# A graph and mixer layer on one core: the gathers of the edge walk wait for the product six steps back instead of twelve

## The chip, the core and the metric

One core of a Trainium2 chip runs the whole program in one launch. The metric is the device time of that launch in microseconds, the median of several runs. The engines are TensorE (PE, matrix products; its weight loads are listed apart as PEld), VectorE (DVE), ScalarE (ACT), GpSimd (POOL) and SyncE (SP). Each runs its own stream of instructions in order and meets the others at semaphores. TensorE's clock is granted between two levels, 1.2 and 2.4 GHz; the profile shows the granted share.

## What is computed

The input is x (6250 rows of 256 floats) and 100,000 edges (`src`, `dst`), sorted by `dst`.

```python
xn = layernorm(x)
# graph part: mean of the neighbours' rows, then a linear layer
neigh = segment_sum(xn[src], dst, 6250) / max(degree, 1)
g = relu(concat(xn, neigh) @ W + b);  g = g / norm(g)
# mixer: linear attention over all rows, 4 heads of 32
m = rmsnorm(attention(rmsnorm(xn)) @ w_out + b_out) + xn
x = x + g + m
# feed-forward: 2 of 8 experts for each row, 256 -> 1024 -> 256
x = x + mixture_of_experts(layernorm(x))
```

## The kernel before

The program has four stages. The first (to about 112 us) normalizes x, multiplies it by the neighbours' half of `W` and stores the product as `z_d` in DRAM, and makes tables of the edges. The second is **the walk** (about 112 to 1212 us). The third makes the graph part and the mixer's sum, chooses the experts and scatters the rows to them. The fourth runs the experts.

The walk goes over the edges in 832 steps, a step being up to 128 consecutive edges whose `dst` lie in one tile of 128 rows. A step has three parts on three engines:

- GpSimd gathers the 128 rows of `z_d` that the edges name (line 648, an indirect DMA of 128 rows of 1 KB) into a slot of a buffer.
- TensorE multiplies a 128 x 128 matrix of zeros and ones (which edge belongs to which row) with the gathered rows into one of four banks of PSUM (line 1664; one product is two MATMUL records in the trace).
- DVE adds the bank to the tile of sums `acc` (line 1225). DVE also builds the zero-and-one matrices, four steps at a time (line 1209).

Eight steps are a block (`STEP_BLOCK`), and there are 104 blocks, numbered from 0. The gathered rows have two halves of eight slots each: even blocks go to the tile `G`, odd blocks to a ring that the profile names `w2s_lent` (as it names much else that lies in the same memory). A block has two groups of four steps (`S_GROUP`). TensorE waits once for each group until its four gathers have landed (`g_in`), and a product also waits until DVE's add of three steps back has freed a bank (`acc_done`). Each product counts up `p_ready` by one.

GpSimd issues the gathers in the order of the steps and does nothing else in the walk. Ahead of the first gather of each group it waits for a value of `p_ready`; the other three gathers of the group follow with no wait of their own.

Between the steps the other work of the stage is written out by hand. In blocks 0 to 47 that is the keys and values of the mixer, in blocks 48 to 53 the attention's context, and from block 54 on, one tile of 128 rows to a block, the mixer's queries and output. There TensorE first makes the products with `xTs` (line 1725), which SyncE loads from DRAM for each tile (line 509), and turns the queries (line 1730) between the sixth and the seventh product, once DVE has normalized them (line 1316). In tiles 1 to 8 (numbered from 0) SyncE also loads the experts' first weights (line 519), and in tiles 9 to 40 a part of their second weights, which DVE splits in two a block later (lines 429 and 430, after its sixth add) and SyncE stores. SyncE issues all of it in one order. After tile 41 it also loads the first groups of the third stage. The third stage begins when DVE has made the last add.

Of the kernel before, what the change touches and what calls it, by code (L numbers as in the profile page):

```python
# [27 lines left out]
STEP_BLOCK = 8  # L28
S_GROUP = 4
# [45 lines left out]
def until(eng, sem, value):  # L75

    if isinstance(value, int) and value <= 0:
        return
    eng.wait_ge(sem, value)


def stand_alone(eng, passed):

    eng.sem_inc(passed, 1)
# [23 lines left out]
def build_program(nc, x, src, dst, gnn_W, gnn_b, w_qkv, mem_kv, w_out, b_out, g_out, g_pre,  # L108
                  Wr, br, ln_g, ln_b, W1, b1, W2, b2, out):
    ctx = ExitStack()  # L110
    with ctx:  # L111
# [9 lines left out]
        def sem(name):  # L121
            return ctx.enter_context(nc.semaphore(name))
# [242 lines left out]
        s = {n: sem(n) for n in names}  # L365
# [236 lines left out]
        def _(pool):  # L602
# [40 lines left out]
            for step in range(STEP_BLOCK * BLOCKS):  # L643
                half, k = step // STEP_BLOCK % 2, step % STEP_BLOCK
                if k % S_GROUP == 0:
                    until(pool, s["p_ready"], step - 2 * STEP_BLOCK + S_GROUP)
                    stand_alone(pool, s["waits_passed"])
                pool.indirect_dma_start(out=G_half[half][:, k, 0:D], out_offset=None, in_=z_d[:, :],  # L648
                                        in_offset=bass.IndirectOffsetOnAxis(ap=srcT[:, step:step + 1], axis=0)
                                        ).then_inc(g_in[half][k // S_GROUP], 16)  # L650
# [355 lines left out]
        def _(dve):  # L1006
# [206 lines left out]
            def walk(i, half, hooks={}):  # L1213
                _, places = nc.values_load_multi_w_load_instructions(
                    acc_at[0:1, ds(STEP_BLOCK * i, STEP_BLOCK)], engines=[mybir.EngineType.DVE], min_val=0, max_val=NT * PAYW,
                    skip_runtime_bounds_check_because="a count of at most NT tiles, times the width of one")
                for k in range(STEP_BLOCK):
                    step = STEP_BLOCK * i + k
                    if k % S_GROUP == 0:
                        until(dve, s["p_ready"], step - S_GROUP)  # L1220
                        build_S(2 * i + k // S_GROUP + 2, 1 - half, k // S_GROUP)
                    dve.wait_ge(s["p_ready"], step + 1)
                    until(dve, s["acc_done"], step)
                    to = acc_flat[:, ds(places[k], ACCW)]
                    dve.tensor_tensor(to, to, bank[k % 4][:, 0:ACCW], ALU.add).then_inc(s["acc_done"], 1)  # L1225
                    if k in hooks:
                        hooks[k]()
# [701 lines left out]
```

## Time and profile before

| | us |
|---|---|
| median of 3 runs | 2089.02 |
| lowest and highest of the runs | 2087.76, 2099.09 |
| profiled execution, its own time | 2098.39 |
| span of the profiled execution (first to last instruction) | 2096.5 |
| busy: PE / PEld / DVE / ACT / POOL | 1602.3 / 1321.9 / 1305.6 / 898.0 / 1183.3 |

The busy times are sums over the whole span. The stages have different limits, so a share of the span says little about one of them; the walk is best read from a stretch of it. The profiled execution is one run, 9.4 us above the median.

### The profile page before, as it was taken

Reading aid. Unit: us, or ns where it says so; the run is one execution under the profiler, and the core shown is the slowest. Engines: PE = TensorE matmul, PEld = TensorE weight load, DVE = VectorE, ACT = ScalarE, POOL = GpSimd, SP = SyncE. Lnnn points to the kernel's source line nnn. Section 1 sums busy time; section 2 is a strip of 40 time slices with the busy share of each in tenths; the row PEclk is TensorE's granted clock in tenths of the full one; section 3 lists DMA queues with packets and bytes.
Section 4 is the critical chain, followed back from the end, with each engine's and each line's share of the span. In section 5 each row is a group of like instructions: output and inputs, shape, how many; then the busy total and the mean of one; then the engine's idle time right before and its main releaser. Section 6 shows DMA issues by size and latency. Waiting matters only on the chain. (4 is left out here: it accounts for less than half of the span.)

```text
span 2096.5 us, 34874 instructions
## 1 busy us (share of the span) xinstructions
PE 1602.3 (76%) x9448; PEld 1321.9 (63%) x9449; DVE 1305.6 (62%) x3579; ACT 898.0 (43%) x1839; POOL 1183.3 (56%) x1186
## 2 busy tenths in 40 slices
PE   1956666666676767887676735559999999999997
PEld 1744454544455544444443425549999999999996
DVE  3744444554454778978786868626666666666663
ACT  2811111111110344435553457526666666666663
POOL 0167777777777777777776717733333333333333
PEclk9989888888888888999898955579999999999998
DMA  5344443434333676776777549655556555565564
GB/s 168 114 126 124 116 116 115 119 116 115 114 114 100 202 253 216 227 222 201 221 223 231 149 153 312 223 159 123 130 133 132 128 135 134 124 137 133 124 136 85
DMA packets 195562, 324.99 MB, mean 155 GB/s; under 512 B 33521, under 2 KB 139785, under 8 KB 194438
## 3 DMA queue, kind: packets, MB, share of 16 engines
q0 software_dynamic: 78912, 205.54, 37.9%
q1 hardware_dynamic: 106022, 114.92, 17.7%
q10 hardware_dynamic: 10527, 3.41, 0.8%
q8 instruction: 36, 0.59, 0.1%
q14 instruction: 65, 0.52, 0.1%
HBM read 244.30 MB, written 80.26 MB: 155 GB/s over the span
## 5 line engine op out<-in xcount | busy, mean ns | idle before, releaser
L1225 DVE TENSOR_TENSOR acc_lent<-acc_lent,bank 128x258 f32 x832 | 350.2, 421 | 346.1 <-PE bank L1664 299.0
L648 POOL DMA_INDIRECT G<-z_d,edge_tabs_lent x416 | 413.5, 994 | 173.1 <-issue 116.1
L648 POOL DMA_INDIRECT w2s_lent<-z_d,edge_tabs_lent x416 | 412.7, 992 | 134.8 <-issue 113.4
L1664 PE MATMUL bank<-w2s_lent 128*128 128x258 f32 x832 | 269.5, 452 | 120.5 <-DMA w2s_lent<-z_d,edge_tabs_lent 106.0
L1664 PE MATMUL bank<-G,S_lent 128*128 128x258 f32 x832 | 257.7, 438 | 119.3 <-DMA G<-z_d,edge_tabs_lent 107.7
L688 POOL DMA_INDIRECT out_dram<-G,acc_lent x112 | 178.9, 1597 | 205.5 <-DVE G L1552 125.2
L1664 PEld LDWEIGHTS bank<-w2s_lent 128*128 128x128 f32 x832 | 168.6, 222 | 189.5 <-DMA w2s_lent<-z_d,edge_tabs_lent 126.8
L1531 DVE TENSOR_TENSOR acc<-w1s,acc 128x512 fp32r<-128x512 f32 x224 | 154.9, 693 | 206.0 <-ACT acc L975 186.7
L1664 PEld LDWEIGHTS bank<-G,S_lent 128*128 128x128 f32 x832 | 164.0, 216 | 182.5 <-DMA G<-z_d,edge_tabs_lent 126.8
L988 ACT ACTIVATE G<-bank,acc_lent 128x256 f32<-128x256 f32 x448 | 188.2, 471 | 196.1 <-PE bank L1847 110.5
L1868 PE MATMUL bank<-w2s,acc 128*128 x896 | 262.9, 293 | 2.1 <-DMA edge_tabs<-w2lo_d 2.1
L1845 PE MATMUL bank<-acc 128*128 128x256 f32 x896 | 257.8, 288 | 3.8 <-DVE acc L1539 3.8
L1846 PE MATMUL bank<-acc 128*128 128x256 f32 x896 | 253.3, 283 | 0.0
L1847 PE MATMUL bank<-acc 128*128 128x256 f32 x896 | 253.3, 283 | 0.0
L1870 PE MATMUL bank<-w2s,acc 128*128 x896 | 252.6, 282 | 0.0
L846 ACT ACTIVATE w1s<-bank,r 128x256 f32<-128x256 f32 x49 | 23.3, 475 | 441.4 <-PE bank L1683 441.4
L1845 PEld LDWEIGHTS bank<-acc 128*128 128x128 f32 x896 | 170.4, 190 | 4.4 <-issue 4.4
L1868 PEld LDWEIGHTS bank<-w2s,acc 128*128 128x128 f32 x896 | 171.1, 191 | 2.3 <-issue 2.3
L1847 PEld LDWEIGHTS bank<-acc 128*128 128x128 f32 x896 | 170.9, 191 | 0.0
L1846 PEld LDWEIGHTS bank<-acc 128*128 128x128 f32 x896 | 170.9, 191 | 0.0
L1870 PEld LDWEIGHTS bank<-w2s,acc 128*128 128x128 f32 x896 | 169.5, 189 | 0.0
L1572 DVE TENSOR_TENSOR acc<-G,acc 128x512 fp32r<-128x512 f32 x224 | 154.3, 689 | 8.2 <-ACT acc L998 8.2
(284 smaller groups left out, 3106.9 us busy)
## 6 DMA issues: line engine op xcount, KB each, us to landing
S<-w2lo_d POOLq DMA_DIRECT2D x56, 512.0 KB, 4.0
edge_tabs<-w2lo_d POOLq DMA_DIRECT2D x56, 512.0 KB
acc_lent<-bucket_d SPq DMA_DIRECT2D x56, 266.0 KB, 3.1
bu_d<-w2s_lent SPq DMA_DIRECT2D x98, 128.0 KB
w2s_lent<-bu_d SPq DMA_DIRECT2D x12, 768.0 KB, 10.8
w1s<-in_L_ffn_W_dram SPq DMA_DIRECT2D x8, 1024.0 KB, 6.3
w2s_lent<-in_L_ffn_W_dram SPq DMA_DIRECT2D x32, 256.0 KB, 5.8
w2hi_d<-w2s_lent SPq DMA_DIRECT2D x32, 256.0 KB
```

Of the source, the lines that this page charges most:

```text
L648: pool.indirect_dma_start(out=G_half[half][:, k, 0:D], out_offset=None, in_=z_d[:, :], in_offset=bass.IndirectOffsetOnAxis(ap=srcT[:, step ...
L688: pool.indirect_dma_start(out=out[:, :], out_offset=bass.IndirectOffsetOnAxis(ap=nid[par][:, j:j + 1], axis=0), in_=ys[par][:, j, :], in_o ...
L988: g = act.activation(raw[q % 2][:, k * MT:(k + 1) * MT], bank[q][:, k * MT:(k + 1) * MT], ACT.Gelu, bias=b1c[1 - par][:, 2 * q + k:2 * q + ...
L1225: dve.tensor_tensor(to, to, bank[k % 4][:, 0:ACCW], ALU.add).then_inc(s["acc_done"], 1)
L1531: dve.tensor_tensor(w1lo[:, :, cols].bitcast(F32R), w1_part(e, q), w1hi[:, :, cols], ALU.subtract).then_inc(s["w1_ready"], 1)
L1572: dve.tensor_tensor(hlo[:, cols].bitcast(F32R), raw[q % 2], hhi[:, cols], ALU.subtract).then_inc(s["h_split"], 1)
L1664: pe.matmul(bank[k % 4][:, 0:ACCW], S_half[half][:, k // S_GROUP, k % S_GROUP, :], G_half[half][:, k, :], start=True, stop=True).then_inc( ...
L1845: pe.matmul(to, hi, x_hi, start=(k == 0), stop=False)
L1846: pe.matmul(to, hi, x_lo, start=False, stop=False)
L1847: m = pe.matmul(to, lo, x_hi, start=False, stop=(k == DC - 1))
L1868: pe.matmul(to[j], hi, w_hi, start=False, stop=False, skip_group_check=True)
L1870: m = pe.matmul(to[j], lo, w_hi, start=False, stop=(c == HC - 1), skip_group_check=True)
```

## The change

Before the first gather of a group that begins at step s, GpSimd waited until `p_ready` had counted s - 12 products, which is when the slots that the group overwrites were last read. It now waits for s - 6. Up to twelve steps could be gathered ahead of the last product that was known to be done, and now up to six. The buffers, their sizes and the other engines' code stay as they were. A value of zero or less is no wait, so the first groups have none: four groups before, two now.

```diff
             for step in range(STEP_BLOCK * BLOCKS):
                 half, k = step // STEP_BLOCK % 2, step % STEP_BLOCK
                 if k % S_GROUP == 0:
-                    until(pool, s["p_ready"], step - 2 * STEP_BLOCK + S_GROUP)
+                    until(pool, s["p_ready"], step - 6)
                     stand_alone(pool, s["waits_passed"])
                 pool.indirect_dma_start(out=G_half[half][:, k, 0:D], out_offset=None, in_=z_d[:, :],
                                         in_offset=bass.IndirectOffsetOnAxis(ap=srcT[:, step:step + 1], axis=0)
                                         ).then_inc(g_in[half][k // S_GROUP], 16)
```

The order of the instructions is the same on every engine. On GpSimd two groups have a wait that had none; this is the start of the walk, blocks 0 (tile `G`), 1 (tile `w2s_lent`) and the first group of block 2, in the difference of the two orders:

```order
 L648 DMA G<-z_d,edge_tabs_lent 128x256 [waits z_out2,z_out1,tables_ready,z_out0]
 L648 DMA G<-z_d,edge_tabs_lent 128x256 x7
-L648 DMA w2s_lent<-z_d,edge_tabs_lent 128x256 x8
+L648 DMA w2s_lent<-z_d,edge_tabs_lent 128x256 [waits p_ready]
+L648 DMA w2s_lent<-z_d,edge_tabs_lent 128x256 x3
+L648 DMA w2s_lent<-z_d,edge_tabs_lent 128x256 [waits p_ready]
+L648 DMA w2s_lent<-z_d,edge_tabs_lent 128x256 x3
 L648 DMA G<-z_d,edge_tabs_lent 128x256 [waits p_ready]
 L648 DMA G<-z_d,edge_tabs_lent 128x256 x3
```

The two groups of block 1 have got a wait, and nothing else has moved. Every later group waits at the same place as before, for a product that lies six steps nearer.

## Rows read from the trace of the kernel before

**Rows 1.** the page, costliest groups: busy us, mean ns | idle before, releaser

```profile
L648 POOL DMA_INDIRECT G<-z_d,edge_tabs_lent x416 | 413.5, 994 | 173.1 <-issue 116.1
L648 POOL DMA_INDIRECT w2s_lent<-z_d,edge_tabs_lent x416 | 412.7, 992 | 134.8 <-issue 113.4
L1664 PE MATMUL bank<-w2s_lent 128*128 128x258 f32 x832 | 269.5, 452 | 120.5 <-DMA w2s_lent<-z_d,edge_tabs_lent 106.0
```

**Rows 2.** us, busy of PE, PEld, DVE, ACT, POOL; clock, DMA share, GB/s

```profile
410.00:460.00 50.00, 34.10 (x120) 25.16 (x121) 25.34 (x60) 6.17 (x15) 38.11 (x40) 0.83 0.40 116
760.00:810.00 50.00, 37.07 (x135) 24.40 (x135) 39.50 (x111) 20.46 (x40) 38.15 (x39) 0.86 0.71 226
1010.00:1060.00 50.00, 37.62 (x131) 23.44 (x129) 40.31 (x113) 24.26 (x41) 36.67 (x38) 0.86 0.74 218
```

**Rows 3.** line 648: duration ns min/median/max, first and last start; idle before it

```profile
L648 POOL DMA_INDIRECT G<-z_d,edge_tabs_lent x416: 943/949/1788, 112.6 to 1192.3; - x139
...
L648 POOL DMA_INDIRECT w2s_lent<-z_d,edge_tabs_lent x416: 945/949/1832, 123.0 to 1203.3; - x139
...
  PE bank L1664: 36.0, 82
```

**Rows 4.** timeline, quiet stretch: start, us, engine, line, tiles [idle before <-releaser]

```profile
399.25 0.95 POOL L648 DMA_INDIRECT w2s_lent<-z_d,edge_tabs_lent  x1 [0.30 <-PE bank L1664]
...
402.02 1.25 PE L1664 MATMUL bank<-w2s_lent 128*128 128x258 f32 x4 [2.88 <-DMA w2s_lent<-z_d,edge_tabs_lent]
...
405.61 0.95 POOL L648 DMA_INDIRECT G<-z_d,edge_tabs_lent  x1 [0.30 <-issue]
```

**Rows 5.** timeline, blocks 86 (tile G) and 87 (tile w2s_lent)

```profile
1023.69 0.95 POOL L648 DMA_INDIRECT w2s_lent<-z_d,edge_tabs_lent  x1 [1.16 <-PE bank L1664]
...
1025.35 1.91 PE L1664 MATMUL bank<-G,S_lent 128*128 128x258 f32 x8
...
1029.09 0.70 PE L1664 MATMUL bank<-G,S_lent 128*128 128x258 f32 x2 [0.81 <-DVE acc_lent L1225]
...
1031.12 0.47 PE L1730 MATMUL bank<-ident,w2s_lent 128*128 128x128 f32 x1 [1.27 <-DVE w2s_lent L1316]
...
1034.21 0.43 DVE L429 CAST w2s_lent<-w2s_lent 128x512 fp32r<-128x512 f32 x1 [1.59 <-DMA w2s_lent<-in_L_ffn_W_dram]
...
1035.87 2.17 PE L1664 MATMUL bank<-w2s_lent 128*128 128x258 f32 x8
...
1038.53 0.67 PE L1664 MATMUL bank<-w2s_lent 128*128 128x258 f32 x2 [0.44 <-DVE acc_lent L1225]
```

**Rows 6.** timeline, blocks 60 (tile G) and 61 (tile w2s_lent)

```profile
742.27 1.12 POOL L648 DMA_INDIRECT G<-z_d,edge_tabs_lent  x1 [0.30 <-issue]
...
748.83 2.09 PE L1664 MATMUL bank<-G,S_lent 128*128 128x258 f32 x4 [4.36 <-DMA G<-z_d,edge_tabs_lent]
...
748.99 0.95 POOL L648 DMA_INDIRECT w2s_lent<-z_d,edge_tabs_lent  x1 [0.30 <-issue]
```

**Rows 7.** who waited for whom, 640 to 860 us: us in total, times, longest

```profile
PE bank L1664 <- DMA w2s_lent<-z_d,edge_tabs_lent: 16.2, 6, 5.2
PE bank L1664 <- DMA G<-z_d,edge_tabs_lent: 15.7, 5, 4.4
```

**Rows 8.** timeline, around the gap: blocks 97 and 99 (w2s_lent), 98 (G)

```profile
1135.52 1.38 POOL L648 DMA_INDIRECT G<-z_d,edge_tabs_lent  x1 [0.31 <-issue]
...
1146.03 2.93 PE L1725 MATMUL bank<-w2s_lent,xTs 128*128 128x384 f32 x4 [8.70 <-DMA xTs<-xnT_d]
...
1148.75 2.74 PE L1664 MATMUL bank<-w2s_lent 128*128 128x258 f32 x8
...
1152.28 0.95 POOL L648 DMA_INDIRECT w2s_lent<-z_d,edge_tabs_lent  x1 [6.42 <-PE bank L1664]
```

**Rows 9.** who waited for whom, 1130 to 1212 us

```profile
PE bank L1664 <- DMA w2s_lent<-z_d,edge_tabs_lent: 5.3, 2, 3.1
PE bank L1664 <- DMA G<-z_d,edge_tabs_lent: 1.9, 1, 1.9
```

## The prediction

> **What bounds the kernel now.** I read the page first, then the busy time by stretch, then the timeline of three places in the walk. The walk is 104 blocks of 8 steps, a step being one gather, one product and one add. GpSimd starts its first gather at 112.6 us and its last at 1203.3 us [rows 3], so the walk is just over half of the span, and what comes after it (the passes over `acc`) cannot begin before the last add. A microsecond lost at the walk's end is a microsecond lost at the end.
>
> In the quiet stretch GpSimd sets the pace: 40 gathers in 50 us [rows 2], 1.25 us each, of which 0.95 us is busy [rows 3] and 0.30 us the engine's own spacing. TensorE waits for gathers there and DVE for TensorE. In the stretches around 760 and 1010 us DVE is busy 39.5 and 40.3 of 50 us and the DMA share is 0.71 to 0.74 instead of 0.40 [rows 2], because SyncE moves the mixer's and the weights' data at the same time. There TensorE falls behind and GpSimd runs ahead as far as its wait lets it: over the whole walk that wait held it 36.0 us in 82 places [rows 3], of which 0.30 us in each is the usual spacing. GpSimd's whole walk, 826.2 us busy [rows 1] and 832 x 0.30 = 249.6 us of spacing, is 1075.8 us. It took 1203.3 + 0.95 - 112.6 = 1091.7 us, so it lost only 15.9 us to everything else. GpSimd is therefore the bound or close to it from end to end.
>
> **The change part by part.** No gather is added, removed or reordered. The order of GpSimd shows two more waits (the two groups of block 1, until now free) and the other waits look at a nearer product. What follows a waiting gather in GpSimd's queue is every later gather; who waits for them is TensorE, and behind it DVE and SyncE's loads. The group of four that begins at step s used to need product s-13 finished and now needs product s-7 (counting steps from 0): the sixth product of the block before for the second half of a block, the second one for the first half. What a wait costs when it binds: the first four products of a block end at 1148.75 + 2.74 = 1151.49 us, the gather that was held for the fourth starts at 1152.28 us [rows 8], 0.8 us later.
>
> Quiet stretch, 112 to 640 us. The last gather of block 27's second half ends at 399.25 + 0.95 = 400.20 us and its product starts at 402.02 us: a landing takes 1.8 us. The fifth and sixth products end at 403.27 us. The gather that would now wait for the sixth starts at 405.61 us [rows 4]. With 0.8 us for waking there are still 1.5 us to spare, block after block, because TensorE follows each landing at once. Cost 0; at most 2 us if a few landings are slow. The two added waits lie here.
>
> Stretch of 640 to 860 us. Here a landing can be slow: the last gather before TensorE's long wait ends at 742.27 + 1.12 = 743.39 us and the product starts at 748.83 us, a landing of 5.4 us [rows 6]. Its sixth product ends at 750.92 us; the gather that stood in the queue at 748.99 us would now start at 751.7 us, 2.7 us late. So of TensorE's 4.36 us wait all but 1.7 us is handed on to GpSimd, which up to now used it for issuing. TensorE waited for gathers 11 times in this stretch, 31.9 us in all [rows 7], 2.9 us each: 11 x (2.9 - 1.7) = 13 us. Below: only the two longest (5.2 and 4.4 us) reach GpSimd, 6 us. Above: all of it, 32 us.
>
> Stretch of 860 to 1130 us, about 25 blocks of 10.5 us (1025.35 to 1035.87 us [rows 5]). Block 87 stands for them. Its first half would wait for the second product of block 86. The four products from 1025.35 us end at 1027.26 us, about 0.45 us apart, so the second ends near 1026.4 us and GpSimd starts at 1027.2 us, and is through with four gathers of 1.25 us at 1031.9 us. They land by 1033.7 us (1.8 us) or 1037.3 us (5.4 us) for a product at 1035.87 us: in time, or 1.4 us late. The second half may start once the sixth product of block 86 (1029.09 + 0.70 = 1029.79 us) has been seen, at 1030.6 us, but GpSimd is still issuing the first half until 1032.2 us. It started at 1023.69 us before. Its last gather ends at 1036.9 us and lands at 1038.7 or 1042.3 us for a product that stood at 1038.53 us [rows 5]: late by 0.2 or by 3.8 us. The block has some slack of its own to swallow that: TensorE waits 1.27 us for DVE between the sixth and seventh products, and DVE 1.59 us for a weight load [rows 5]. I take the landing in the middle, 3.6 us, since the trace has both kinds: the first half is then in time and the second late by 2.0 us, less the 1.27 us, 0.7 us a block, 25 x 0.7 = 18 us. Below: landings of 1.8 us, nothing. Above: landings of 5.4 us, 25 x (3.8 - 1.27) = 63 us.
>
> The gap near 1140 us. TensorE waits 8.70 us for the load of `xTs`, to 1146.03 us. During it GpSimd now issues all of block 98 (from 1135.52 us) and stops 6.42 us before block 99, which it starts at 1152.28 us [rows 8]. With the new wait block 98 needs the second product after the gap, near 1150.6 us, and starts at 1151.4 us. At 1152.3 us GpSimd is then eight gathers less 0.9 us behind, 8 x 1.25 - 0.9 = 9.1 us. From there to the end GpSimd sets the pace again: TensorE's waits for gathers in the last stretch sum to 5.3 + 1.9 us [rows 9]. Cost 9 us; at least the 7.2 us of those waits, at most 9.1 + 3.6 = 13 us with a slow first landing.
>
> Sum: 0 + 13 + 18 + 9 = 40 us. The profiled execution, on whose rows this is made, took 2098.4 us (its span of 2096.5 us and 1.9 us around it) and would become 2138 us; it lies 9.4 us over the median of the runs, near their highest (2099.1 us), so the forecast for the median is 2089.0 + 40 = 2129 us. The bounds add to 13 and 110 us.
>
> A rule on landings bears on the two middle terms. In the rows a landing takes 1.8 us in quiet and 5.4 us beside SyncE's traffic [rows 4, 6]. The Trainium skill, "DMA: Bandwidth & Descriptors", section "Anatomy of one DMA — SWDGE (gpsimd) path", gives each such DMA about 2.0 us and its bytes over 436 GB/s, an estimate of 2.3 us for one gather of 128 KB. By that rule the second half lands 0.7 us late, inside the 1.27 us, the two middle terms vanish and the sum is 9 us. The quiet row agrees with it roughly; the 5.4 us row does not.
>
> **The rivals.** *Nothing measurable:* landings stay near 1.8 us once gathers are issued later, and every late half is swallowed; only the gap remains, 2089 + 9 = 2098 us. For it: TensorE's 1.27 us wait stands in the block [rows 5]. Against it: the 5.4 us landing [rows 6] at a DMA share above 0.7 [rows 2]. The page's estimate above is this rival. The forecast begins to hold where landings beside the traffic pass 2.9 us (1.8 us, and the 1.27 us of wait less the 0.2 us by which the short landing is late already). Chance 0.15.
>
> *Faster:* a gather that starts later stays out of the way of SyncE's loads. DVE waits 1.59 us a block for a weight load [rows 5] and TensorE for `xTs`; if those loads land earlier, blocks shorten. The most this can give is what GpSimd lost, 15.9 us, so 2073 us; it decides if a load gains more than GpSimd loses by waking 0.8 us late. Against it: the same bytes move in each block, and GpSimd has no time to make up. Chance 0.05.
>
> *Much slower:* landings stay at 5.4 us through the late stretch and the delay passes through every block, 2 + 32 + 63 + 13 = 110 us, 2199 us; half-way to it, 2164 us. For it: a late second half also makes the next block's products late, which the next gathers wait for. Against it: the first half has 2.2 us in hand at a short landing, and DVE's 1.59 us wait can swallow more. Chance 0.2.
>
> That the change does nothing can be left out: at 1023.69 us GpSimd starts a group whose new wait, the sixth product of block 86, ends 6.1 us later [rows 5].
>
> **How the numbers follow.** The forecast, 2129 us, has chance 0.6 and its own range is 2108 to 2155 us. About 0.5% (10 us) is what a measurement of this kernel can tell from no change. All of the forecast and of the much slower case lie beyond it: slower 0.8, same 0.15, faster 0.05. The range of 2097 to 2170 us leaves out the faster case, the upper part of the much slower one and a little at the lower edge.
>
> **What would show it.** Right, if in the changed profile GpSimd's idle time before its gathers that ends on TensorE rises from 36.0 us to about 80 to 110 us, nearly all after 640 us; if the quiet stretch still has 40 gathers in 50 us; if blocks between 860 and 1130 us take about 11.3 us instead of 10.5 us; if the gap near 1140 us ends with GpSimd one block behind; and if the stages after the walk keep their lengths. It is wrong if GpSimd waits in the quiet stretch, if the second halves land before TensorE asks for them, or if SyncE's loads get shorter.

## The result, and the profile after

The changed kernel took 2186.98 us (median of 8 runs, 2182.78 to 2190.43) against 2091.74 us before (median of 8 runs beside them): a ratio of 1.0451, 95% interval 1.0433 to 1.0469, 95 us slower. The forecast was 2129 us with a range of 2097 to 2170 us. The direction was right. The loss is 95 us where 40 us were forecast, and the time lies above the range.

The page of the changed kernel, costliest groups, as in [rows 1]:

```profile
L1225 DVE TENSOR_TENSOR acc_lent<-acc_lent,bank 128x258 f32 x832 | 350.6, 421 | 460.3 <-PE bank L1664 419.0
L648 POOL DMA_INDIRECT G<-z_d,edge_tabs_lent x416 | 408.7, 982 | 222.4 <-issue 105.4
L648 POOL DMA_INDIRECT w2s_lent<-z_d,edge_tabs_lent x416 | 410.0, 986 | 181.6 <-issue 106.9
L1664 PE MATMUL bank<-w2s_lent 128*128 128x258 f32 x832 | 285.8, 479 | 182.4 <-DMA w2s_lent<-z_d,edge_tabs_lent 182.4
```

The work on a gather or an add did not become longer (GpSimd's gathers into `G` 408.7 us for 413.5). TensorE's products did a little (285.8 us for 269.5, line 1664 with `w2s_lent`); why is told below. What grew most is waiting: TensorE for gathers, DVE for TensorE, and GpSimd for TensorE, as line 648 shows (duration ns min/median/max, first and last start; idle before it, times):

```profile
L648 POOL DMA_INDIRECT G<-z_d,edge_tabs_lent x416: 940/946/1937, 112.6 to 1281.7; - x139
L648 POOL DMA_INDIRECT w2s_lent<-z_d,edge_tabs_lent x416: 940/946/1981, 123.0 to 1292.0; - x139
...
  PE bank L1664: 149.3, 152
```

The wait went from 36.0 us in 82 places to 149.3 us in 152, and the last gather from 1203.3 to 1292.0 us [rows 3]. That is 88.7 us, all of the 86.5 us by which the spans of the two profiled executions differ (2183.0 and 2096.5 us): from the last gather to the end of the span it is 891 us, before 893 us. The same stretches as in [rows 2] (busy of PE, PEld, DVE, ACT, POOL; clock, DMA share, GB/s) say where:

```profile
410.00:460.00 50.00, 34.21 (x123) 24.95 (x122) 25.29 (x62) 6.17 (x15) 38.12 (x40) 0.83 0.39 114
760.00:810.00 50.00, 26.91 (x96) 19.18 (x95) 28.72 (x82) 15.86 (x30) 29.21 (x31) 0.76 0.65 209
1010.00:1060.00 50.00, 33.49 (x115) 23.78 (x115) 35.84 (x100) 22.85 (x39) 31.92 (x33) 0.78 0.62 189
```

The quiet stretch still has its 40 gathers; near 760 us there are 31 for 39, near 1010 us 33 for 38. The waits of GpSimd between 860 and 1130 us (us in total, times, longest) are not one late group now and then:

```profile
POOL w2s_lent L648 <- PE bank L1664: 28.1, 21, 5.3
POOL G L648 <- PE bank L1664: 27.2, 21, 3.0
```

What they are shows in one block and a bit of the timeline (start, us, engine, line, tiles [idle before <- releaser]; `SPq` rows are SyncE's DMA issues):

```profile
1059.04 0.94 POOL L648 DMA_INDIRECT G<-z_d,edge_tabs_lent  x1 [2.14 <-PE bank L1664]
...
1061.48 0.32 SPq L504 DMA_DIRECT2D bu_d<-w2s_lent  x1
...
1061.52 1.91 PE L1664 MATMUL bank<-G,S_lent 128*128 128x258 f32 x8
...
1062.79 0.95 POOL L648 DMA_INDIRECT G<-z_d,edge_tabs_lent  x1 [0.30 <-PE bank L1664]
...
1064.64 0.46 SPq L511 DMA_DIRECT2D bu_d<-w2s_lent  x1
...
1068.15 2.09 PE L1664 MATMUL bank<-G,S_lent 128*128 128x258 f32 x4 [4.66 <-DMA G<-z_d,edge_tabs_lent]
...
1070.13 0.42 PE L1730 MATMUL bank<-ident,w2s_lent 128*128 128x128 f32 x1
...
1071.02 0.94 POOL L648 DMA_INDIRECT w2s_lent<-z_d,edge_tabs_lent  x1 [1.85 <-PE bank L1664]
...
1080.43 2.09 PE L1664 MATMUL bank<-w2s_lent 128*128 128x258 f32 x4 [4.14 <-DMA w2s_lent<-z_d,edge_tabs_lent]
...
1083.30 0.94 POOL L648 DMA_INDIRECT G<-z_d,edge_tabs_lent  x1 [2.34 <-PE bank L1664]
```

This is a **closed circle**, once around in each block. GpSimd issues the second half from 1059.04 to 1063.74 us (4.70 us); it has landed at 1068.15 us (4.41 us later; SyncE issued seven transfers from 1061.48 to 1064.64 us); TensorE makes the fifth and sixth products until 1070.24 us (2.09 us); GpSimd has seen the sixth and starts the next second half at 1071.02 us (0.78 us). The four sum to 11.98 us, the distance of the two second halves. The next round takes 12.28 us. A block took about 10.5 us before [rows 5]. Nothing else paces this one: DVE waits, and TensorE no longer waits for DVE ahead of line 1730. Of the 42 rounds that start in blocks 54 to 95, GpSimd was held for the sixth product in 36, and its next second half started 0.77 us (median) after that product's count.

The clock takes part. The same two stretches of products by granted clock (PE, PEld, DVE, ACT, POOL; clock, DMA share, GB/s), the first four of the block and then the two after the wait, of this round and of the next:

```profile
1061.50:1063.50 2.00, 1.98 (x10) 1.42 (x8) 1.86 (x5) 0.00 (x0) 1.65 (x2) 1.00 0.49 150
1068.10:1070.30 2.20, 2.15 (x6) 1.60 (x7) 0.42 (x1) 0.00 (x0) 0.95 (x1) 0.50 0.84 291
1074.30:1076.30 2.00, 1.99 (x10) 1.43 (x8) 1.41 (x5) 0.00 (x0) 1.26 (x3) 1.00 0.72 193
1080.40:1082.60 2.20, 2.17 (x6) 1.62 (x7) 0.42 (x1) 0.00 (x0) 0.56 (x1) 0.50 0.95 340
```

Four products take 1.91 us at 2.4 GHz; after 4 to 5 us of standing still two take 2.09 us at 1.2 GHz.

For the experiments I cut the walk into the stretches below and read from each trace the starts of the gathers and the count of each group's landing. "Block" is the mean distance of two blocks' first gathers, "landing" the median time from the end of a group's fourth gather to its count, first half / second half. All in us. Blocks 18 to 33 lie in the quiet stretch.

| kernel | 18-33: block | 54-63: block (landing) | 64-77: block (landing) | 78-95: block (landing) |
|---|---|---|---|---|
| before | 10.23 | 10.34 (2.2 / 2.4) | 10.43 (4.3 / 1.9) | 10.79 (1.9 / 4.5) |
| after | 10.25 | 12.85 (1.8 / 5.5) | 12.23 (1.8 / 4.5) | 12.45 (1.9 / 4.6) |
| second half alone at six | 10.29 | 12.69 (2.5 / 5.6) | 12.07 (2.2 / 4.8) | **10.63 (4.3 / 1.9)** |
| first half alone at six | 10.26 | 11.78 (1.9 / 2.3) | 11.37 (1.8 / 4.1) | 11.81 (2.2 / 2.8) |
| seven | 10.21 | 12.46 (2.2 / 5.6) | 11.36 (2.1 / 3.4) | 11.43 (2.7 / 2.9) |
| eight | 10.19 | 10.42 (3.2 / 2.0) | 10.51 (3.5 / 1.9) | 10.60 (4.7 / 1.9) |
| five | 10.55 | 13.40 (1.8 / 4.9) | 12.83 (1.8 / 4.6) | 13.83 (1.8 / 4.5) |
| light, before (2) | 10.24 | 10.18 (2.6 / 2.4) | 10.51 (1.8 / 3.3) | 10.35 (1.9 / 2.7) |
| light, after (2) | 10.24 | 13.05 (1.9 / 5.9) | 11.07 (1.8 / 3.3) | 11.29 (1.8 / 3.4) |

Before against after, blocks 54 to 63 lost 25.1 us, 64 to 77 25.2 us, 78 to 95 29.7 us, and all the rest 8.7 us.

### The profile page after: what moved, and what is told of

It is laid out like the page before. It is cut to its first block and busy times, and to the rows that moved or that the text cites. A ratio compares the mean times of both kernels' runs of the same rounds, so it can differ in the third digit from the quotient of the medians.

```text
span 2183.0 us, 34874 instructions
## 1 busy us (share of the span) xinstructions
PE 1633.7 (75%) x9448; PEld 1356.2 (62%) x9449; DVE 1310.0 (60%) x3579; ACT 902.1 (41%) x1839; POOL 1175.9 (54%) x1186
## 5 line engine op out<-in xcount | busy, mean ns | idle before, releaser
L648 POOL DMA_INDIRECT G<-z_d,edge_tabs_lent x416 | 408.7, 982 | 222.4 <-issue 105.4
L1664 PE MATMUL bank<-w2s_lent 128*128 128x258 f32 x832 | 285.8, 479 | 182.4 <-DMA w2s_lent<-z_d,edge_tabs_lent 182.4
L1664 PE MATMUL bank<-G,S_lent 128*128 128x258 f32 x832 | 284.5, 477 | 182.8 <-DMA G<-z_d,edge_tabs_lent 182.4
L1664 PEld LDWEIGHTS bank<-w2s_lent 128*128 128x128 f32 x832 | 180.7, 236 | 248.3 <-DMA w2s_lent<-z_d,edge_tabs_lent 210.0
L1664 PEld LDWEIGHTS bank<-G,S_lent 128*128 128x128 f32 x832 | 179.6, 234 | 246.5 <-DMA G<-z_d,edge_tabs_lent 208.5
```

Of the source, the lines that this page charges most:

```text
L1664: pe.matmul(bank[k % 4][:, 0:ACCW], S_half[half][:, k // S_GROUP, k % S_GROUP, :], G_half[half][:, k, :], start=True, stop=True).then_inc( ...
```

## The experiments

The expectations speak of three theories. *Loop*: the circle above, paced by the landing of the second half. *Run-ahead* or *distance*: each step of lead that is taken away costs, whichever half and whatever traffic. *Collision*: gathers that start later meet SyncE's transfers, wherever they wait.

**Which half.** The wait at six for one half of a block alone, twelve for the other.

```diff
-                    until(pool, s["p_ready"], step - 6)
+                    until(pool, s["p_ready"], step - (12 if k == 0 else 6))   # second half alone
+                    until(pool, s["p_ready"], step - (6 if k == 0 else 12))   # first half alone
```

> Only the second half of a block waits for six steps back; the first half waits for twelve as before. Theory of the loop: in the busy stretch (about 670 to 1200 us) a second half waits for the sixth product of the block before, is issued in 4.7 us, lands 4.6 us later and is followed by its own sixth product 1.8 us on, with 0.8 us for the wake-up: about 12 us a block where 10.5 us were taken before, and nothing in that circle can be shortened. It holds for the second half alone, so nearly all of the loss stays: 2170 to 2190 us. Rival, run-ahead: what was lost is the depth of the queue, some 16 us for each step of it, so half of the waits loosened gives back about half: 2140 us.

> Only the first half of a block waits for six steps back (the second product of the block before), the second half for twelve as before. Theory of the loop: from the second product, 0.8 us and twice 5 us of issuing, 4.6 us for the second half to land, then some 5.5 us through the other products and the mixer's product to the second product of the block after: 21 us for two blocks, as long as the blocks are anyway; what is left is the gap near 1140 us: 2095 to 2105 us. Rival, run-ahead: half of the loss stays, about 2140 us. Rival, collision: gathers that are issued later land among SyncE's transfers and land later; the first halves are issued as late as in the changed kernel, so a good part of the loss stays, 2120 us or more.

Measured: second half alone 2146.35 us, ratio 1.0258 (1.0223 to 1.0292); first half alone 2150.4 us, 1.0268 (1.0226 to 1.0309). Both totals miss what the loop theory wanted, and the pair by itself looks like run-ahead. The stretches tell it otherwise. With the second half alone, blocks 54 to 77 lose as much as the changed kernel does (23.5 and 22.9 us), and blocks 78 to 95 lose nothing (-3.0 us), with the same wait. What differs there is the landing: 4.3 us on the first half, which is free, and 1.9 us on the second. The windows of that kernel at either side:

```profile
860.00:910.00 50.00, 36.80 (x129) 21.57 (x128) 37.13 (x101) 17.42 (x32) 32.18 (x33) 0.90 0.64 192
1010.00:1060.00 50.00, 36.05 (x132) 22.19 (x131) 41.16 (x115) 24.16 (x42) 37.81 (x39) 0.92 0.77 225
```

33 gathers in 50 us, then 39, at the higher DMA share. So the same wait of six costs where the slow landing falls on the second half, and nothing where it falls on the first.

Which half is slow goes with SyncE's burst of transfers, which begins with line 504. In the changed kernel it begins 2.2 to 2.4 us after the second half's first gather (medians of the three stretches). With the second half alone at six it begins 2.2 and 2.5 us after it in blocks 54 to 77, but 4.8 us ahead of it in blocks 78 to 95, beside the first half; one such block:

```profile
1024.09 1.08 POOL L648 DMA_INDIRECT w2s_lent<-z_d,edge_tabs_lent  x1 [0.30 <-issue]
...
1024.37 0.32 SPq L504 DMA_DIRECT2D bu_d<-w2s_lent  x1
...
1029.23 0.98 POOL L648 DMA_INDIRECT w2s_lent<-z_d,edge_tabs_lent  x1 [0.31 <-issue]
```

The kernel before has both cases: 4.0 us ahead of the second half in blocks 64 to 77, where the first half is slow, and 1.2 us after its start in blocks 78 to 95, where the second is.

The first half alone closes another circle, over two blocks: its wait needs the second product of the block before, and that product stands behind the whole second half of the block before it. One round of it, from block 83 to block 85:

```profile
1017.36 1.06 POOL L648 DMA_INDIRECT w2s_lent<-z_d,edge_tabs_lent  x1 [3.64 <-PE bank L1664]
...
1032.49 2.09 PE L1664 MATMUL bank<-w2s_lent 128*128 128x258 f32 x4 [6.47 <-DMA w2s_lent<-z_d,edge_tabs_lent]
...
1041.22 1.06 POOL L648 DMA_INDIRECT w2s_lent<-z_d,edge_tabs_lent  x1 [3.68 <-PE bank L1664]
```

GpSimd issues both halves in 9.8 us, the second lands 5.3 us later, the products from there to the second of the next block take 8.0 us, and GpSimd wakes 0.8 us later: 23.9 us for two blocks. The block between has a quick landing (1.8 us), and its first half isn't held, so the medians in the table hide the turn. The expectation had put the landing at 4.6 us and the way to that product at 5.5 us and was too low for that.

**How far back.** The same line with `step - 7`, `step - 8`, `step - 5`.

> Seven steps back for every group. The second half then waits for the fifth product of the block before, the first that its landing releases, instead of the sixth. Theory of the loop: the circle loses the step from the fifth to the sixth product, about 1.0 us a block in 42 blocks: 2140 to 2150 us. Rival, run-ahead: one step of six, 16 us: 2171 us. Rival, collision: gathers start 1 us earlier and land as late: about 2175 us.

> Eight steps back for every group. The second half then waits for the fourth product of the block before, which the landing of that block's first half releases and not its own. Theory of the loop: the circle of one block is gone, the next one goes through two blocks in about 17 us and holds nothing up: 2092 to 2105 us, a jump of 40 us and more from seven. Rival, run-ahead: two steps of six, 2155 us. Rival, collision: little changes, 2150 us or more.

> Five steps back for every group. The second half then waits for the seventh product of the block before. Theory of the loop (second half issued 4.7 us, landed 4.4 us, followed by the product it is tied to, 0.8 us wake-up, a closed circle of 12.0 us in the changed kernel): the circle grows by the step from the sixth to the seventh product, 1.2 us a block in 42 blocks, 50 us: about 2237 us (2220 to 2255). Rival, run-ahead: 16 us more, 2203 us.

Measured: seven 2144.74 us, 1.0256 (1.0218 to 1.0294); eight 2100.51 us, 1.0044 (1.0026 to 1.0062); five 2233.77 us, 1.0684 (1.0659 to 1.0709). The loop theory's times met all three; run-ahead missed all three, and collision the two that it spoke of. It is not a slope of so much a step: from eight to twelve there are 9 us, from seven to eight 44 us. Counting in groups of four steps says why. At six a group needs the second product of the group two back, at seven its first: the circle has two groups' time, some 10.5 us, for issue, landing, one or two products and waking. At eight it needs the last product of the group three back: three groups' time, 15.7 us, against 4.7 + 4.5 + 2.1 + 0.8 = 12.1 us. At five there is one more product in the circle, and even the quiet stretch begins to lose.

At seven the time was met, but not by the circle of one block throughout. Between blocks 64 and 88 slow and quick landings mostly take turns, and a round spans two blocks:

```profile
1010.44 0.95 POOL L648 DMA_INDIRECT G<-z_d,edge_tabs_lent  x1 [1.97 <-PE bank L1664]
...
1030.66 2.09 PE L1664 MATMUL bank<-w2s_lent 128*128 128x258 f32 x4 [5.11 <-DMA w2s_lent<-z_d,edge_tabs_lent]
...
1032.68 0.95 POOL L648 DMA_INDIRECT G<-z_d,edge_tabs_lent  x1 [2.03 <-PE bank L1664]
```

GpSimd issues three halves without a stop (15.2 us), the last lands 5.0 us later, its first product takes 1.3 us and the waking 0.8 us: 22.2 us. That the expectation, reckoned for one block, fits here too is partly luck.

**The landing and SyncE's traffic.** Most of the second weights' traffic was left out of the walk: a sixteenth of each part is loaded, an eighth of each split part stored. In a first pair the experts' weights were filled in unsplit by ScalarE's queue in blocks 18 to 33; in a second pair nothing was filled, and the experts read the unsplit weights from the input. The outputs of all four differ from the reference's for that.

```diff
-    sp.dma_start(to[... q * QW:(q + 1) * QW] ..., frm)
+    sp.dma_start(to[... q * QW:q * QW + D // 2] ..., frm[:, 0:D // 2])
-    sp.dma_start(w2raw..., w2_parts[ds(e, 1), q]...)
+    sp.dma_start(w2raw...[:, 0:1, 0:D // 2], w2_parts[ds(e, 1), q]...[:, 0:1, 0:D // 2])
+    act.dma_start((w2hi_d, w2lo_d)[t % 2][e]..., W2[e]...)            # first pair, blocks 18 to 33
-    eng.dma_start(w2s_r[...], w2hi_d[e])                              # second pair
+    eng.dma_start(w2s_r[...], w2_plain[e])
```

> The kernel before with most of SyncE's weight traffic in the walk left out: in each of the 32 blocks that load, split and store a quarter of an expert's second weights, only a sixteenth of it is loaded and an eighth stored (the halves of the second weights are filled with unsplit weights by ScalarE's queue in the quiet stretch instead, so the experts' output isn't the reference's). Both theories: GpSimd's issuing is the bound, blocks of 10.1 to 10.3 us instead of 10.5 to 10.8: 2070 to 2090 us.

> The changed kernel with the same traffic left out. Theory of the loop: a second half lands in about 2.2 us instead of 4.4 us, the circle is 4.7 + 2.2 + 1.8 + 0.8 = 9.5 us, shorter than the 10.0 us that eight gathers take to issue, and holds nothing up. Left are the nine blocks with the first weights' loads (20 us) and the gap (9 us): 25 to 40 us above the kernel before with the same traffic left out. Rival, run-ahead: the loss does not ask what the DMA engines carry, 80 to 95 us above it.

Measured: 2084.15 us, 0.9965 (0.995 to 0.9979), and 2189.08 us, 1.0466 (1.0443 to 1.049): 105 us apart, where 25 to 40 us was expected. The total missed twice over. In the profiled pair 55 us were lost in blocks 54 to 95, where the second half landed in 5.7, 3.2 and 3.3 us (the table's stretches) and not in the 2.2 us expected. Another 45 us were lost in blocks 0 to 47, since the fill was traffic too. In blocks 18 to 33, where the changed kernel lost nothing, a block now took 12.33 us with a landing of 4.9 us, while the old wait with the same fill kept 10.17 us (landing 4.1 us). The two kernels in the once quiet stretch, the light one with the wait at twelve and then the one at six:

```profile
410.00:460.00 50.00, 34.02 (x122) 25.15 (x123) 23.84 (x56) 6.83 (x15) 38.12 (x40) 0.76 0.71 214
```

```profile
410.00:460.00 50.00, 29.41 (x99) 22.26 (x100) 21.31 (x52) 5.28 (x12) 30.19 (x32) 0.76 0.57 177
```

40 gathers and 32. The loss was moved there with the traffic, and in the timeline of the second kernel it is the same circle, between two issues of ScalarE's queue (`ACTq`), with no mixer's queries around it (the edit moves line 648 to 649 and 1664 to 1669):

```profile
419.98 0.55 ACTq L862 DMA_DIRECT2D w2hi_d<-in_L_ffn_W_dram  x1
...
427.63 2.09 PE L1669 MATMUL bank<-w2s_lent 128*128 128x258 f32 x4 [5.22 <-DMA w2s_lent<-z_d,edge_tabs_lent]
...
430.50 0.94 POOL L649 DMA_INDIRECT G<-z_d,edge_tabs_lent  x1 [2.56 <-PE bank L1669]
...
432.64 0.58 ACTq L862 DMA_DIRECT2D w2lo_d<-in_L_ffn_W_dram  x1
...
440.44 2.09 PE L1669 MATMUL bank<-G,S_lent 128*128 128x258 f32 x4 [5.08 <-DMA G<-z_d,edge_tabs_lent]
...
443.32 0.95 POOL L649 DMA_INDIRECT w2s_lent<-z_d,edge_tabs_lent  x1 [2.65 <-PE bank L1669]
```

12.82 us from one second half to the next. The Trainium skill, "DMA: Bandwidth & Descriptors", section "Issuing engines are not separate DMA queues", says that transfers of the scalar, sync and gpsimd engines run on the same 16 DMA engines and interleave; this pair agrees, since traffic of ScalarE's queue did to the landing what SyncE's does.

> The kernel before with most of the traffic of the experts' second weights left out of the walk and put nowhere else: a sixteenth of each part is loaded, an eighth of each split part is stored, and the experts read the unsplit weights from the input in place of the split ones (the same bytes; their outputs are not the reference's). All theories: 2065 to 2090 us, and no GpSimd wait of note in the walk.

> The same with the wait at six steps back. Loop theory: the quiet stretch loses nothing, blocks 54 to 63 still lose about 25 us (the first weights' loads are kept), blocks 64 to 95 lose 10 to 30 us in place of 55 since the landing of the second half falls from 4.5 us to about 3.3 us; in all 45 to 75 us over the light kernel before. If the distance of six itself costs, whatever the traffic: blocks 64 to 95 lose 50 to 60 us again, in all 85 to 105 us.

Measured for the second pair: 2081.51 us, 0.9931 (0.9905 to 0.9958), and 2149.12 us, 1.0263 (1.0239 to 1.0287): 67.6 us apart, as the loop theory had it. Blocks 54 to 63, whose first weights' loads were kept, lost 28.7 us; blocks 64 to 95 lost 24.8 us in place of 54.9 us, with the second half landing in 3.3 to 3.4 us in place of 4.5 us.

**The burst earlier in the block.** DVE's split and the add of the output bias, on which SyncE's stores wait, moved behind the fourth add: with the changed wait, with the second half alone at six, and, as a control, with the wait of before.

```diff
-                    hk[6] = lambda: b_o2(t - 1)
+                    hk[3] = lambda: (b_q2(t), b_o2(t - 1))
-                    return {**hooks(t), 5: split_w2}
+                    return {**hooks(t), 3: lambda: (b_q2(t), split_w2(), b_o2(t - 1))}
```

> The changed kernel with two pieces of DVE's work, the split of the second weights and the mixer's last step, moved from after the sixth and the seventh add to after the fourth. SyncE's burst of stores and loads, which follows them, then starts some 4 us earlier in the block, and no longer at the moment when the second half's last gathers are issued. Theory of the loop with its part on the collision: the burst now falls on the first half, whose landing has time, the second half lands in 2 to 3 us, and most of the loss goes: 2100 to 2130 us. Loop alone (landings are long wherever the burst stands, since the DMA engines are busy): 2170 to 2190 us. Run-ahead: no change, 2187 us.

> Only the second half of a block waits for six steps back, and DVE's split and the add of the output bias are made after the fourth add instead of the sixth and seventh, so SyncE's burst is issued earlier in the block. Loop theory, with the landing set by the burst: with the second half alone at six the loss was 23.5 us in blocks 54 to 63 and 22.9 us in blocks 64 to 77, where its landing took 4.5 to 4.9 us; with the burst moved the second half landed in 2.7 to 3.1 us, so the circle is 4.7 + 2.9 + 2.1 + 0.8 = 10.5 us, no longer than a block: 2090 to 2110 us. If the moved work does not free the second half, or itself lengthens the blocks: 2140 to 2160 us. If distance alone costs: 2140 us, as with the second half alone.

> The kernel before (twelve steps back) with DVE's split and the add of the output bias moved behind the fourth add, as in the two kernels with the moved burst. Loop theory: the moved work has no cost of its own, since at twelve the circle spans two blocks and is not closed in time; blocks 64 to 77 keep about 10.4 us: 2083 to 2103 us, and what the two kernels with the moved burst lost (2141 and 2151 us) is the wait's. Rival: the moved work itself lengthens the blocks, most in blocks 64 to 77 (to about 12 us, as in both those kernels, 22 us): 2110 to 2140 us.

Measured: 2150.93 us, 1.0286 (1.0263 to 1.031); 2141.02 us, 1.0225 (1.0201 to 1.0248); control 2132.31 us, 1.0213 (1.0194 to 1.0233). The first two missed the loop theory's totals, and the control shows why: the moved work costs 44 us by itself. Blocks 64 to 77 take 12.1 us in the control, and between 775 and 940 us TensorE waits there for DVE's rows of the output (us in total, times, longest; 6.6 us in the kernel before):

```profile
PE bank L1740 <- DVE w2s_lent L1344: 19.1, 6, 3.3
```

So these three say less than they were made for. Beside the control, the whole change costs 0.7% instead of 4.5%, and the second half alone nothing that can be told. That fits the loop (longer blocks hold the circle), but a longer block hides any wait, so I take it as agreeing, not as proof.

**The clock.** Idle products on TensorE between the fourth and the fifth product of the 49 blocks that have a tile, 54 to 102 (the expectations say 54 to 95), into the bank that the fifth product then overwrites: 20 with the old wait, 20 and 32 with the new.

```diff
+                    if k == S_GROUP and -1 in hooks:
+                        until(pe, s["acc_done"], step - 3)
+                        for _ in range(20):
+                            pe.matmul(bank[0][:, 0:2 * P], before[:, :], ones_b[:, :]..., start=True, stop=True)
                     if k % S_GROUP == 0:
                         pe.wait_ge(g_in[half][k // S_GROUP], 16 * S_GROUP * (turn + 1))
```

> The kernel before with 20 idle products of 256 columns on TensorE (results overwritten) between the fourth and the fifth product of blocks 54 to 95: about 0.11 us each at the full clock, 2.1 us a block. TensorE has about 2 us a block to spare there: 2090 to 2130 us. It is the control for the next two.

> The same 20 idle products with the wait at six steps back, where TensorE otherwise stands still for 4 to 5 us ahead of the fifth product. If the halved clock after that wait is a part of the loss (the two products of the circle take 2.15 us in place of 1.20 in some 29 blocks of 42): 20 to 35 us less than the changed kernel, 2150 to 2167 us, and the two products in 1.2 us in most blocks. If the clock has no part, or falls all the same: 2180 to 2200 us.

> The same with 32 idle products, 3.4 us a block at the full clock, still less than the wait. If the clock is a part: 2145 to 2165 us, unless the fill is late itself (at the low clock it takes 6.8 us, longer than the wait). If not: 2190 us or more.

Measured: 2103.68 us, 1.0048 (1.0031 to 1.0066); 2172.65 us, 1.0392 (1.0364 to 1.042); 2175.21 us, 1.0404 (1.0387 to 1.0422). More work made the changed kernel 14 us faster, less than the 20 to 35 us expected. A round of the circle with 20 idle products (line 1663; line 1664 has become 1669):

```profile
1046.48 2.36 PE L1663 MATMUL bank<-ones_b,before 128*128 128x256 bf16 x20
...
1049.77 1.14 PE L1669 MATMUL bank<-w2s_lent 128*128 128x258 f32 x4 [0.94 <-DMA w2s_lent<-z_d,edge_tabs_lent]
```

TensorE waits 0.94 us more, and the two products take 1.14 us in place of 2.09. From landing to the sixth product's count, the changed kernel took 2.1 us or more in 29 of the 42 blocks and mostly 1.2 us in the others; with 20 idle products it took that long in 9. The 20 blocks at 0.95 us are 19 us, near the 14 us that were won. Beside its own control the loss is 69 us in place of 95 us. So the halved clock is about 14 to 26 us of the loss. The second half's landing stayed as long as in the changed kernel (5.6, 4.8 and 4.5 us in the three stretches), and the rest of the loss with it.

**Farther back.** A wait ahead of every second gather, fourteen steps back.

```diff
-                if k % S_GROUP == 0:
-                    until(pool, s["p_ready"], step - 2 * STEP_BLOCK + S_GROUP)
+                if k % 2 == 0:
+                    until(pool, s["p_ready"], step - 14)
```

> The other way: a wait ahead of every second gather, for the product fourteen steps back, the farthest that the sixteen slots allow. Loop theory: the circle of two blocks has slack already at twelve (0.11 to 0.17 us of GpSimd's wait per group in blocks 78 to 95, 36 us over the walk, of which 11 us is more than the usual spacing), so at most 10 us can be won: 2078 to 2092 us, ratio 0.995 to 1.001. If the distance itself costs in proportion (95 us for six steps): 2058 us. If 208 more waits cost GpSimd 0.1 us each: 2110 us.

Measured: 2093.87 us beside 2093.98 us, ratio 0.9994 (0.9981 to 1.0008). The run shows nothing to be won beyond twelve, and no kernel here that computes the whole result beats the kernel before.

## Why the prediction was wrong

By the prediction's own stretches (cut at the starts of blocks 51, 72 and 97), the terms of 0, 13, 18 and 9 us came out as 3, 42, 42 and 2 us.

**Right.** The quiet stretch kept 40 gathers in 50 us; its 3 us are mostly what was left of one wait of 4.8 us ahead of block 49. The loss lies where SyncE's traffic lies, it is a wait of GpSimd on the sixth product, and the stages behind the walk kept their length. The waking of GpSimd, 0.8 us, came out at 0.78 us.

**The last gap** cost what was forecast, but little of it shows.

```profile
1225.11 2.92 PE L1725 MATMUL bank<-w2s_lent,xTs 128*128 128x384 f32 x4 [5.61 <-DMA xTs<-xnT_d]
...
1241.21 0.95 POOL L648 DMA_INDIRECT w2s_lent<-z_d,edge_tabs_lent  x1 [0.30 <-issue]
```

Block 99 starts 16.1 us after TensorE has got `xTs`, where it had been 6.25 us [rows 8]: 9.9 us for 9.1 us forecast. But `xTs` came only 79 us later than before, while the walk was already 86.5 us behind at block 97, so the stretch as a whole added 2 us, less than the lower bound of 7.2 us.

**The step that failed** is "25 blocks x 0.7 = 18 us", and the same reasoning in "11 x (2.9 - 1.7) = 13 us". They measured 42 us each. The signs set for them were passed as well: GpSimd's wait is 149.3 us for 80 to 110, and a block takes 12.2 to 12.5 us in blocks 64 to 95 for 11.3. Three things were wrong, two in how the delay was followed and one in the size of a term.

First, the 1.27 us. The prediction subtracted TensorE's wait between the sixth and seventh products [rows 5] as slack that swallows a late landing. That wait stands *behind* the sixth product, and GpSimd's next second half waits for the sixth. The slack lies outside the circle and cannot shorten it. DVE's 1.59 us wait for the weight load, named as further cover, comes after its sixth add and so lies outside too. Both waits all but vanished in the changed trace, and the lost time did not: the circle went round without them.

Second, one pass was taken for the steady state. The prediction held block 86's products at their old times and asked how late block 87 would be, 2.0 us. But block 87's late products hold back block 88's gathers by as much, and so on; the lateness doesn't end at a block's edge, and the block becomes as long as the circle. The sum to make was 4.7 us of issue + landing + two products + 0.8 us, against 10.5 us. With the prediction's own 3.6 us and its 0.45 us for a product it is 10.0 us, which fits just under a block; with what the changed trace shows (4.4 to 5.5 us, and mostly 2.15 us for the products) it is 12.0 to 13.2 us. By the table a block became 1.7 to 2.5 us longer, and over the 42 blocks from 54 to 95 that is 80 us. So with 3.6 us even the right sum would have found no loss: it takes the longer landing and the slower products.

**The landing** is the third, and the term that was mis-sized. "I take the landing in the middle, 3.6 us, since the trace has both kinds" took a quantity with two values for one with a mean. In blocks 64 to 95 the half beside SyncE's issues lands in 4 to 5.5 us, the other in 1.8 to 2 us. Before, the slow one changed from one half to the other between stretches and neither mattered. With the new wait it stays on the second half, since the issue of the second half and SyncE's burst both follow the sixth product of the block before (1059.04 and 1061.48 us above). That the two are tied together is read from the timeline, the steady 2.2 to 2.4 us between them and the kernel in which they came apart (blocks 78 to 95, second half alone); why they came apart at about block 78 stays open.

With the 4.6 us of blocks 78 to 95 in place of 3.6 us, the prediction's way of counting gives 1036.9 + 4.6 - 1038.53 = 3.0 us, less the 1.27 us, and 25 x 1.7 = 43 us for the 42 us measured. That it comes so near is luck. It subtracts 1.27 us that are no slack, and it counts 1.6 us (1030.6 to 1032.2 us) for which GpSimd is still issuing the first half, while in the changed trace GpSimd stands idle 1.85 us ahead of the second half.

The Trainium skill's estimate, 2.3 us for such a gather ("DMA: Bandwidth & Descriptors", section "Anatomy of one DMA — SWDGE (gpsimd) path"), is near what the quiet stretch shows, 1.8 us from the end of the issuing instruction and 2.8 us from its start. Beside the traffic the measured 4.4 to 5.5 us decide.

**The rivals.** *Much slower* (2199 us, half-way 2164 us, chance 0.2) came nearest, and by the mechanism that was written there: late products hold back the next gathers. The two things said against it, the 2.2 us that the first half has in hand and DVE's 1.59 us, were beside the point, since neither is in the circle. *Nothing measurable* rested on the same 1.27 us and on landings of 1.8 us. *Faster* didn't happen: DVE's wait for the weight load went away and gave nothing.

## What to carry to other kernels

When a change shortens how far one engine may run ahead, write down the circle that the new wait closes (issue, landing, the work up to the awaited event, waking) and compare it with the time that the program gives it: if the circle is shorter, the wait costs nothing; if it is longer, every round becomes as long as the circle. Only waits that lie *inside* the circle are slack, and a time with two values goes into it by its slow value if the slow case is tied to the circle's own phase. The lead to choose is where the circle gets one more group's time: here eight steps cost 9 us, seven 53 us.

## What the runs showed of the chip

A 128 x 1 KB gather's landing went from 1.8 us alone to 4.4 to 5.5 us where another queue's burst was issued beside it. The loss did not follow the mean DMA share: the kernel with the second half alone lost nothing at 0.77 and much at 0.64. And TensorE's wait for a landing was paid twice: after 4.66 us of standing still its clock was at 1.2 GHz, two products took 2.09 us where 1.14 us is enough, and 20 idle products in that wait made the slowed kernel 14 us faster.
